# Rotary tables loaded by DMA instead of built on GpSimd, with the first projections regrouped

**Trace summary.** How to read it: one execution, slowest core, us unless ns; L and a number is a source line. 1 busy time by engine, 2 the same in 40 slices (tenths; PEclk the granted TensorE clock), 3 DMA queues, 4 the chain that set the end, 5 groups by cost and what they waited for, 6 DMA issues and landing times.

```text
span 171.5 us, 3275 instructions
## 1 busy us (share of the span) xinstructions
PE 157.3 (92%) x1072; PEld 112.7 (66%) x1072; DVE 122.6 (71%) x350; ACT 82.1 (48%) x155; POOL 52.9 (31%) x73
## 2 busy tenths in 40 slices
PE   6499988989899999999999999999999999999981
PEld 6399665848668777556877865666678656564430
DVE  3759899798898988773789977865678665744411
ACT  3142772334399535232697617024897522973110
POOL 8799418460633340400060611100606111000000
PEclk9999999999999999999999999999999999999999
DMA  4960000000000000000100000000200000010002
GB/s 156 332 214 0 0 4 2 4 0 0 0 6 2 2 0 4 0 0 4 33 28 0 0 0 0 0 0 0 61 2 0 4 0 0 0 48 15 0 0 61
DMA packets 5568, 4.21 MB, mean 25 GB/s; under 512 B 794, under 2 KB 5172, under 8 KB 5556
## 3 DMA queue, kind: packets, MB, share of 16 engines
q1 hardware_dynamic: 5140, 3.53, 6.9%
q10 hardware_dynamic: 416, 0.52, 0.8%
HBM read 3.01 MB, written 1.05 MB: 24 GB/s over the span
## 4 chain that ended last, share of the span: by engine, by line
PE 71%; DVE 14%; issue 6%; POOL 3%; ACT 3%; DMA 2%; DVEq 0%; POOLq 0%; ACTq 0%
PE bY L1192 17%; PE bS L1072 6%; PE bC L1179 5%; PE bU L250 5%; PE bU L252 4%; PE bU L251 4%; PE bV L1131 4%; PE bO L1108 3%; PE bY L996 2%; DVE XN L664 2%; PE bO L1102 2%; PE bV L1122 2%; PE bV L250 2%; PE bX L1053 2%; DMA X<-x 2%
## 5 line engine op out<-in xcount | busy, mean ns | idle before, releaser
L1192 PE MATMUL bY<-HG,DW 128*128 128x512 f32 x64 | 31.6, 593 | 0.0
L356 POOL TENSOR_TENSOR RR<-MS,NHALF 128x8 f32<-128x8 f32 x8 | 13.6, 1700 | 56.5 <-DVE MS L735 56.5
L502 ACT ACTIVATE HB<-bU,UB 128x512 f32<-128x512 f32 x36 | 24.4, 690 | 13.2 <-PE bU L252 12.7
L832 DVE TENSOR_TENSOR HG<-bC,HB 128x512 f32<-128x512 f32 x32 | 22.1, 691 | 11.7 <-PE bC L1179 9.3
L250 PE MATMUL bU<-XH,UWH 128*128 128x512 f32 x36 | 18.9, 524 | 0.1
L1179 PE MATMUL bC<-CT,SEL 128*128 128x512 f32 x32 | 16.9, 529 | 1.1 <-DVE HG L832 1.0
L1072 PE MATMUL bS<-QBD,KT 128*128 128x512 f32 x28 | 14.7, 608 | 1.1 <-DVE S L726 0.6
L1192 PEld LDWEIGHTS bY<-HG,DW 128*128 128x128 f32 x64 | 11.6, 190 | 5.2 <-issue 3.8
L375 POOL TENSOR_TENSOR RS<-VE,NHALF 128x2 f32<-128x2 f32 x8 | 6.0, 746 | 28.8 <-DVE VE L764 28.7
L252 PE MATMUL bU<-XH,UWL 128*128 128x512 f32 x36 | 14.2, 395 | 0.0
L251 PE MATMUL bU<-XL,UWH 128*128 128x512 f32 x36 | 14.1, 392 | 0.0
(11 more groups left out here) (151 smaller groups left out, 351.8 us busy)
## 6 DMA issues: line engine op xcount, KB each, us to landing
out<-OUT SPq DMA_DIRECT2D x8, 128.0 KB, 1.9
X<-x SPq DMA_DIRECT2D x7, 128.0 KB, 4.9
UW<-upw SPq DMA_DIRECT2D x1, 576.0 KB, 5.8
DW<-dnw SPq DMA_DIRECT2D x1, 576.0 KB, 6.3
W<-wqkvg ACTq DMA_DIRECT2D x1, 384.0 KB, 4.0
CN<-const SPq DMA_DIRECT2D x1, 228.5 KB, 3.3
X<-x ACTq DMA_DIRECT2D x1, 128.0 KB, 2.8
WO<-wot SPq DMA_DIRECT2D x1, 128.0 KB, 6.0
```

What stands on the lines that cost most here:

```text
L356: pool.tensor_tensor(RR[:, p], MS[:, p], NHALF[:, 0:2 * H], ALU.pow).then_inc(rr.sem, 1)
L502: act.activation(HB[:, k, :], bU[k % 2][:, :], ACT.Silu, bias=UB[:, e:e + 1]).then_inc(hid.sem, 1)
L832: dve.tensor_tensor(HG[:, k % RING, :], bC[:, :], HB[:, k, :], ALU.mult).then_inc(gated.sem, 1)
L1192: pe.matmul(bY[:, :], DW[:, w], HB[:, 0, :] if k == 0 else HG[:, k % RING, :], start=(k == 0), stop=(k == E)).then_inc(down.sem, 1)
```

**Timings so far.**

| what | value |
|---|---|
| median of 3 runs | 172.55 us (172.54 to 173.57) |
| the profiled execution | 173.23 us |
| its span, first to last instruction | 171.5 us |
| PE busy | 157.3 us (92%) |
| DVE busy | 122.6 us (71%) |
| ACT busy | 82.1 us (48%) |
| POOL busy | 52.9 us (31%) |
| HBM read / written | 3.01 MB / 1.05 MB |

**Reference program.**

```python
x = x + attn(layernorm(x))
x = x + ffn(layernorm(x))

# attn: 4 heads, q and k 32 wide, v and g 64 wide
q, k = rotary(xn @ Wq.T), rotary(xn @ Wk.T)      # cos/sin by token and frequency
scores = (q * 32**-0.5 @ k.T) * decay_mask       # causal, gamma[h] ** (t - s)
o = scores @ v
out = (rms_norm(o) * g_norm_w * silu(xn @ Wg.T)) @ Wo.T

# ffn: one shared expert and 8 routed ones, the best 2 by softmax weight
shared = silu(xn @ sh_up_w + sh_up_b) @ sh_down_w + sh_down_b
h = silu(xn @ up_w[e] + up_b[e])
y = sum_e comb[:, e] * (h @ down_w[e] + down_b[e])
```

**Modification.** The host computes finished rotary tables, cos and sin already multiplied by the decay factors, in one array of 4 groups x 128 partitions x 1024 float32, 512 KB for each group. SP loads them into one tile ROT by four DMAs, one for each group, each with its own semaphore. The 16 table instructions on POOL, the semaphore `tables` and the tiles COS and SIN go. CN shrinks from 457 to 65 columns, 33 KB.

SP's order of loads changes: the first rotary table stands directly behind its half of x, then come x of group 1, CN, GW, UW, WO, GN, the second table, UB, DB, DW, x of groups 2 and 3, and the last two tables.

`rotary` waits for the load of its group, in the loop for all four. `state(0, 0)` and `route_a` wait for CN as well. On DVE `stats1(1)` moves behind `rotate(0, 1)`. The two ACT copies of the bias rows become `split_biases()`, behind `gates(1, 0)`, and `low_biases()` moves behind `stats1(3)`. On PE all q, k and v projections of group 0 stand together ahead of `qk_t(0, 0)`, and `keep_busy(8)` goes while a `keep_busy(6)` comes ahead of the scores.

```diff
@@ SP @@
             load_x(sp, 0, 0)
+            load_rotary(0)
+            for b in range(B):
+                load_x(sp, 1, b)
             sp.dma_start(CN[:, :], const).then_inc(ld_c.sem, 16)
             sp.dma_start(GW[:, :], gatew).then_inc(ld_gw.sem, 16)
             sp.dma_start(UW[:, :], upw).then_inc(ld_up.sem, 16)
-            for g in range(1, GROUPS):
-                for b in range(B):
-                    load_x(sp, g, b)
-            sp.dma_start(DW[:, :], dnw).then_inc(ld_dn.sem, 16)
             sp.dma_start(WO[:, :, :], wot).then_inc(ld_wo.sem, 16)
             sp.dma_start(GN[:, :], gnw).then_inc(ld_gn.sem, 16)
+            load_rotary(1)
             sp.dma_start(UB[:, :], upb).then_inc(ld_ub.sem, 16)
...
+            sp.dma_start(DW[:, :], dnw).then_inc(ld_dn.sem, 16)
+            for g in range(2, GROUPS):
+                for b in range(B):
+                    load_x(sp, g, b)
+            load_rotary(2)
+            load_rotary(3)
@@ POOL @@
             rstd1(0)
-            tables_of(0)
             causal_mask()
-            tables_of(1)
-            tables_of(*range(2, CHUNKS))
             rstd1(1)
@@ ACT @@
                 act.copy(UWH[:, :], UW[:, :]).then_inc(uw_hi.sem, 1)
+
+            def split_biases():
                 act.wait_ge(ld_db.sem, 48)
...
             gates(1, 0)
+            split_biases()
             squares(1, 0)
@@ DVE @@
                 if isinstance(g, int):
-                    dve.wait_ge(tables.sem, 2 * g + p + 1)
+                    dve.wait_ge(ld_rot[g].sem, 16)
                 else:
-                    dve.wait_ge(tables.sem, CHUNKS)
+                    for t in ld_rot:
+                        dve.wait_ge(t.sem, 16)
...
             rotate(0, 0)
-            low_biases()
-            stats1(1)
             rotary(0, 1)
             rotate(0, 1)
+            stats1(1)
...
             stats1(3)
+            low_biases()
             x2_lo(0, 1)
@@ PE @@
             proj_qk(0, 0)
-            keep_busy(8)
+            proj_qk(0, 1)
             proj_v(0, 0)
+            proj_v(0, 1)
             qk_t(0, 0)
-            proj_qk(0, 1)
             proj_g(0, 0)
-            proj_v(0, 1)
+            keep_busy(6)
             scores(0, 0)
             scores(0, 1)
```

More of the change, by code:

```diff
@@ L43 @@
 GAMMA = [1.0 - 2.0 ** (-5 - h) for h in range(H)]
[L46 to L49, removed]
+THR0 = 0
 GCH0 = THR0 + E * E
@@ L63, in constants @@
     cos, sin = np.cos(angle), np.sin(angle)
-    rot = np.concatenate([cos, -sin, sin], axis=1).reshape(CHUNKS, P, ROTW).transpose(1, 0, 2)
     token = np.arange(P, dtype=np.float64)[:, None]
@@ L68, in constants @@
     dec_k = gamma ** (P - 1.0 - token)
+    dec = np.concatenate([dec_q, dec_k], axis=1)[None, :, :, None, None]
+    cos = cos.reshape(CHUNKS, P, 1, 1, half) * np.ones((1, 1, 1, 2, 1))
+    sin = sin.reshape(CHUNKS, P, 1, 1, half) * np.array([-1.0, 1.0]).reshape(1, 1, 1, 2, 1)
+    rot = np.stack([(t * dec).reshape(CHUNKS, P, QK) for t in (cos, sin)], axis=2)
+    rot = rot.reshape(GROUPS, 2, P, 2, QK).transpose(0, 2, 1, 3, 4)
     i, j = np.arange(E)[:, None], np.arange(E)[None, :]
@@ L72, in constants @@
     gch = np.repeat(np.array(GAMMA) ** P, DK)[:, None]
-    return np.concatenate([rot.reshape(P, -1), dec_q, dec_k, np.tile(thr.reshape(1, -1), (P, 1)), gch],
-                          axis=1).astype(np.float32)
+    const = np.concatenate([np.tile(thr.reshape(1, -1), (P, 1)), gch], axis=1)
+    return const.astype(np.float32), rot.reshape(GROUPS, P, -1).astype(np.float32)
 def later(g):
@@ L94, in at, with retention_moe_kernel @@
         return (g + 1 if self.primed else g) * self.per + n
-def retention_moe_kernel(nc, x, wqkvg, wot, gnw, upw, upb, dnw, dnb, gatew, const, out):
+def retention_moe_kernel(nc, x, wqkvg, wot, gnw, upw, upb, dnw, dnb, gatew, const, rotary_tables, out):
     ctx = ExitStack()
@@ L126, in retention_moe_kernel @@
         CN = sb("CN", [P, NCONST])
-        COS = sb("COS", [P, CHUNKS * QK])
-        SIN = sb("SIN", [P, CHUNKS * QK])
+        ROT = sb("ROT", [P, CHUNKS * 2 * QK])
         IDN = sb("IDN", [P, P])
@@ L202, in retention_moe_kernel @@
         ld_x = [sig(f"ld_x{g}") for g in range(GROUPS)]
+        ld_rot = [sig("ld_rot0"), sig("ld_rot1"), sig("ld_rot2"), sig("ld_rot3")]
         ld_w, ld_c, ld_wo, ld_gn, ld_up, ld_ub, ld_dn, ld_db, ld_gw = (
             sig(n) for n in ("ld_w", "ld_c", "ld_wo", "ld_gn", "ld_up", "ld_ub", "ld_dn", "ld_db", "ld_gw"))
-        db_zero, idn_zero, idn, mask_fill, mask, sel_zero, sel_first, sel_self, sel, nhalf, tables, s_zero, bd_zero, cx_set = (
+        db_zero, idn_zero, idn, mask_fill, mask, sel_zero, sel_first, sel_self, sel, nhalf, s_zero, bd_zero, cx_set = (
             sig(n) for n in ("db_zero", "idn_zero", "idn", "mask_fill", "mask", "sel_zero", "sel_first", "sel_self",
-                             "sel", "nhalf", "tables", "s_zero", "bd_zero", "cx_set"))
+                             "sel", "nhalf", "s_zero", "bd_zero", "cx_set"))
         w_hi, w_lo, uw_hi, uw_lo, gw_hi, gw_lo, wog, db_hi, db_lo = (
@@ L269, in _, with load_rotary @@
         def _(sp):
+            def load_rotary(g):
+                n = 4 * QK
+                sp.dma_start(ROT[:, g * n:(g + 1) * n], rotary_tables[g]).then_inc(ld_rot[g].sem, 16)
             load_x(sp, 0, 0)
+            load_rotary(0)
+            for b in range(B):
+                load_x(sp, 1, b)
             sp.dma_start(CN[:, :], const).then_inc(ld_c.sem, 16)
@@ L319, in rstd1 @@
                                    NHALF[:, 0:TILES], ALU.pow).then_inc(rs1.sem, 1)
[L321 to L340, removed]
             def causal_mask():
@@ L675, in rotary @@
                 if isinstance(g, int):
-                    dve.wait_ge(tables.sem, 2 * g + p + 1)
+                    dve.wait_ge(ld_rot[g].sem, 16)
                 else:
-                    dve.wait_ge(tables.sem, CHUNKS)
+                    for t in ld_rot:
+                        dve.wait_ge(t.sem, 16)
                 if later(g):
                     dve.wait_ge(rot.sem, rot.at(g - 1, p + 1))
-                cos = COS[:, bass.ds(g * 2 * QK + p * QK, QK)]
-                sin = SIN[:, bass.ds(g * 2 * QK + p * QK, QK)]
+                cos = ROT[:, bass.ds(g * 4 * QK + 2 * p * QK, QK)]
+                sin = ROT[:, bass.ds(g * 4 * QK + (2 * p + 1) * QK, QK)]
                 half = DK // 2
@@ L723, in state @@
                     dve.wait_ge(s_zero.sem, 1)
+                    dve.wait_ge(ld_c.sem, 16)
                 for h in range(H):
@@ L1396 @@
         "gatew": arr("L0_ffn_gate_w").T,
-        "const": constants(),
     }
+    feeds["const"], feeds["rotary_tables"] = constants()
     feeds = {name: np.ascontiguousarray(a) for name, a in feeds.items()}
```

**Outcome.** Change in run time: -0.88%.

The new kernel takes 171.31 us (170.56 to 171.41, six runs) against 172.56 us: a ratio of 0.9912 with a 95% interval of 0.9884 to 0.994. It is faster by 1.25 us by the medians. The forecast was 171.7 us, 0.85 us gained, in a range of 170.7 to 173.0. Three executions among the runs further down took 389 to 854 us; the medians given there include them and would move by at most 0.03 us without them.

The account below looks back on a forecast made before the run. The prediction took the path to group 0's scores as the bound: head 0.8 - 0.2 = 0.6 us, scores 1.05 earlier with PE's order, less 0.2 for bias rows, 0.85 gained: 172.55 - 0.85 = 171.7 us, range 170.7 to 173.0.

Parts of the forecast that it names:

- the signs: Trace marks expected if right, among them qk_t(0, 0) near 15.2, clock rise near 14, scores near 17.75.
- The normalisation: DVE's normalize1(0) at the head: tables leaving POOL free 0.8 us, bounds 0.55 and 1.40.
- More comes free: Rival at the head: all 1.40 us of normalize1 return, x isn't late; 170.75 to 171.35 us; chance 0.18.
- The tables' other cost: POOL's tables, some 10 us: the path doesn't wait for that engine at the scores.
- The loads: Start of the chain: ACT's half of x comes 0.2 us late, bounds nothing and 0.87; other loads hidden.
- PE's order: PE between proj_qk(0, 0) and the scores: 18 matmuls in a row; scores 1.05 us earlier, head's 0.6 included.
- PE sets it: Start of qk_t(0, 0): PE's matmuls end at 15.2, after QKR is ready at 14.64.
- The clock: PE's rise from 1.2 to 2.4 GHz during group 0's projections, at 14.4 or, if moved along, 13.8 us.
- The late clock: Rival at the 18 matmuls and keep_busy(6): clock rises later, 173.4 us, up to 174; chance 0.10.
- Bias rows: DVE near 45 us: low_biases ahead of x2_lo(0, 1) loses 0.2 us, between nothing and 0.6; ACT's copies hidden.
- The added waits for loads: ld_c and three more waits in the loop's rotary: cost nothing, bounded by 0.2 us.

Follow-up runs that it names:

- the clock held: New kernel with keep_busy(15) for the first keep_busy(10): 170.53 us; kernel before with keep_busy(17) in that place: 171.88 us.
- the bias rows early: New kernel with the bias copies behind the split of the up-weights and the subtraction between stats1(1) and masked(0, 0): 170.83 us.

**Why the prediction was right, and where its terms were off.**

The time lay in the range and the direction was right. The total was 0.4 us short, and three of its terms were wrong. With the clock held the tables and loads brought 1.73 us and not 0.6 (0.8 less 0.2), the orders 0.23 or less and not 0.45, and the bias rows cost 0.61 and not 0.2. The errors partly cancel, so the nearness of the total is in part luck. Two of the signs were missed as well: `qk_t(0, 0)` came at 14.21 and not near 15.2, the scores at 16.68 and not near 17.75, with the clock up near 12.5 and not near 14.

*The normalisation*: predicted to gain 0.6 to 0.9 us, 0.8 taken; it took 0.89 us less (2.50 to 1.61), and ended 0.76 us earlier since it started 0.13 us later. The last instruction (7.78 to 8.11) stands behind the affine_select's end at 7.78. The mechanism held: POOL's memsets and affine_select hold DVE's tensor_scalar as the tables did. What the forecast didn't have is that the meeting has two outcomes, 1.61 us and 1.12 us for the same code. "More comes free" is thus what the profiles of two kernels show; the best of the new kernel's runs (170.56) has the size for it, but no trace shows that it is that.

*The tables' other cost*: this is the term that was mis-sized. It was set to nothing ("an engine that the path doesn't wait for"), and only `normalize1` and `low_w` were looked at. The rows of DVE with and without tables, clock held, show 0.59 and 0.29 us for the bias subtraction, 0.96 and 0.69 for the second QKR. Both stand ahead of the first `masked`, 0.57 us together. The forecast had read the 0.59 us of the earlier trace rows as stretched by a table, and put some 0.3 us without POOL into the price of the bias rows' new place; that the head gains the difference was left out. (In the profile of before, clock not held, the second QKR took 0.69 us, for the tables had ended; there only the bias subtraction of the two was stretched.)

*The loads*: 0.2 us was taken for the late half of x. The statistics started at 3.81 against 3.67, but over all profiled executions at 3.62 to 3.82 with the new loads and at 3.64 to 3.78 with the old: no delay can be told. W's copy started 0.81 us later in this pair (0.9 forecast; 6.03 to 6.35 against 5.39 to 5.94 over all), `low_w` never waited, the up-weights were there when ACT came. The sharing of the DMA engines that the Trainium skill describes ("DMA: Bandwidth & Descriptors", section "Issuing engines are not separate DMA queues") shows in W, where it is hidden, and not in x.

*PE's order*: 0.45 us was booked on it (1.05 less 0.6). Alone it brought nothing, with DVE's order too it brought 0.1 us in the kernel before, and 0.23 or less in the new one. The step that failed is "PE sets it": the scores' start was taken for the end of the head, and `masked`, which DVE reaches only behind its own queue, was not followed. The profile of before hides it: DVE waits for PE at `masked`, but only for 0.22 us.

*The clock*: the forecast took 14.4 or 13.8 for the rise. It came near 12.5 in the new kernel's profile, 13.3 with the order alone, 14 with the tables alone, 11.4 with the bias rows early. The granted clock of the whole span differs between executions of one kernel too (0.98 to 1.00 with the order alone). Holding it gives 0.75 us to either kernel. The late clock, the slower rival, didn't come.

*Bias rows*: 0.2 us was booked, 0.48 to 0.61 measured. ACT's copies were hidden, as forecast. On DVE the subtraction took 0.29 us, as estimated, but `x2_lo` began 0.45 us later in relation to `x2_t` (44.57 - 42.88 against 46.16 - 44.92), and `state(1, 0)` with it. And one wait was missed: ACT waits for `db_lo` ahead of its loop, so `keys_t(1, 1)` now stood behind DVE's subtraction and began 0.42 us later in relation to `qk_t` (44.88 - 43.68 against 46.50 - 45.72). `scores(1, 2)` starts 0.15 us behind the end of `state(1, 0)` in both kernels, as forecast, so the trace puts the price on DVE's queue.

The added waits for loads cost nothing that the trace shows.

**What to carry to other kernels.**

What POOL's work costs is not read from POOL's row, but from each DVE instruction beside it that reads or writes only SBUF, compared with the same instruction when POOL is idle; sum it over DVE's queue up to the first instruction that the other engines wait for. A shorter PE queue was worth nothing here while the consumer of its result was in order behind other work: follow the stage to the evacuation, not to the matmul. And before moving work to a "free" place, list every queue that waits for its semaphore, also those that wait only once ahead of a loop.

**What the runs showed of the hardware.**

Who is held when DVE and POOL meet on SBUF differed between kernels whose code is the same at that place. The same four tensor_scalar instructions took 1.61 us beside fills of 0.64 and 0.64 us, or 1.12 us beside fills of 0.83 and 1.66 (the memsets and the affine_select). A subtraction of two SBUF tiles (`low_w`) took 0.94 us with POOL idle, 0.95 beside the memsets and 1.40 beside a table. An addition of two SBUF tiles took 0.69 us alone, 0.72 beside a table that took 1.06, and 1.18 when it was held itself. The time of the clock's rise moved between 11.4 and 14.4 us in kernels that differ little at the head, and a fall was seen near 9.2 us, behind a stretch in which PE had no work for 2.1 us; with PE's hole shortened to some 1.3 us (`keep_busy(15)`) the steps of the projections stayed at 0.12 us from the first one on.
